# One row ring in the last stage, three shared-expert chunks beside the routing, and one group's choice split over two stages

### What does this kernel compute?

```python
x = layernorm(x + attention(x))                                  # B=2, T=2048, C=512
scores = sqrt(softplus(x @ gate_w.T))
_, idx = top_k(scores + gate_b, 2)
cw = einsum('tk,tke->te', take_along_axis(scores, idx), one_hot(idx, 8))
y = sum(expert(x, w1[e], w2[e], w3[e], cw[:, e]) for e in range(8))   # silu(x w1) * (x w3) * cw, then w2
z = expert(x, sw1, sw2, sw3)                                     # the shared expert
return layernorm(x + y + z)                                      # no scale, no offset
```

### What was edited?

The last stage keeps all rows in one ring of four buffers: `total0` is loaded into a buffer, `total1` is accumulated on it, the shared result is added in place, the rows are normalized in place and stored from there. Before, six buffers held rows (four for sums, two for results). `COMES` sets the order of the chunks and the step at which each is measured: 0, 3, 1, 4, 2, 5, 6, 7; each waits for its own accumulation. Three chunks of the shared expert, not two, are done in `last_lists`, with four `halves` buffers instead of two, so five are left for the end. The wait for the last additions of `routed_experts` moves from GpSimd at its end to SyncE at the start of `finish_tokens`. The last part (5) of the fourth group's choice moves from `mix` to `last_lists`; of the first three groups it comes one slot later.

```diff
+BESIDE_CHUNKS = 3
+HALVES = 4
...
-    LISTED_AFTER = (4, 7, 14, 22)
+    LISTED_AFTER = (4, 7, 14, 21)
...
-                for part, after in enumerate((0, 1, 1, 2, 3, 3) if g == LEFT - 1 else range(6)):
+                for part, after in enumerate((0, 1, 1, 2, 3) if g == LEFT - 1 else (0, 1, 2, 3, 4, 6)):
...
-        self.x1 = [sb(f"x1n{i}", [P, SUB, C], F32) for i in range(2)]
-        self.halves_loaded = [sem(f"s_halves_loaded{i}") for i in range(2)]
+        self.halves = [*keep["halves"], *(sb(f"halves{i}", [P, 2, KC, CH], F16) for i in range(len(LATE), HALVES))]
+        self.halves_loaded = [sem(f"s_halves_loaded{i}") for i in range(HALVES)]
...
+    def load_halves(self, eng, d, j):
+
+        i = j % HALVES
+        eng.dma_start(self.halves[i][:, :, :, :], d["x1_halves"][self.order[j]]).then_inc(self.halves_loaded[i], 16)
...
-            pe.wait_ge(self.halves_loaded[j % 2], (j - len(LATE)) // 2 * 16 + 16)
+
+            pe.wait_ge(self.halves_loaded[j % HALVES], (j // HALVES + (0 if j % HALVES < len(LATE) else 1)) * 16)
...
-    LAST = len(LATE) * sh.UN
-    rt, picks, logits = keep["route"], keep["picks"], keep["logits"]
...
-            for j in range(2):
-                sp.dma_start(sh.x1[j][:, :, :], rows(d["x1"], sh.order[j])).then_inc(sh.x1_loaded[j], 16)
             for stored in keep["halves_stored"]:
                 sp.wait_ge(stored, (NT // SUB - len(LATE)) // 2 * 16)
-            for j in range(2):
+            for j in (0, 1):
+                sp.dma_start(x1[j][:, :, :], rows(d["x1"], sh.order[j])).then_inc(sh.x1_loaded[j], 16)
+            sh.load_halves(sp, d, 2)
+            sh.load_halves(sp, d, 3)
+            for j in range(BESIDE_CHUNKS):
                 sp.wait_ge(sh.up_ready, (j + 1) * sh.UN)
-                sp.dma_start(sh.halves[j][:, :, :, :], d["x1_halves"][sh.order[j + 2]]).then_inc(sh.halves_loaded[j], 16)
-            for j in range(2):
+                sh.load_halves(sp, d, j + HALVES)
                 sp.wait_ge(sh.y_read, (j + 1) * SUB)
-                sp.dma_start(rows(d["total0"], sh.order[j]), sh.x1[j][:, :, :]).then_inc(base_stored, 16)
+                sp.dma_start(rows(d["total0"], sh.order[j]), x1[j % 2][:, :, :]).then_inc(base_stored, 16)
+                if j + 2 < BESIDE_CHUNKS:
+                    sp.wait_ge(base_stored, (j + 1) * 16)
+                    sp.dma_start(x1[j % 2][:, :, :], rows(d["x1"], sh.order[j + 2])).then_inc(sh.x1_loaded[j % 2], 16)
...
+            route_pe(nc, pe, rt, G - 1, ps_r)
...
+            route_dve(nc, dve, rt, logits, keep["logits_copied"], G - 1, (5,), ps_r, NT)
             route_dve(nc, dve, rt, logits, keep["logits_copied"], G, range(5), ps_r, NT)
...
-                if V == sh.UN + 1:
-                    finish(0)
+                if V % sh.UN == 1:
+                    finish(V // sh.UN - 1)
             sh.split_low(dve, LAST - 1)
-            finish(1)
+            finish(BESIDE_CHUNKS - 1)
...
-            for i in range(2):
-                pool.wait_ge(y_added[i], NTILE // 2 * 16)
...
-    EARLY = len(LATE)
+    EARLY = BESIDE_CHUNKS
     FIRST, END = EARLY * sh.UN, NCHUNK * sh.UN
+
+
+    COMES = ((0, FIRST + 2), (3, 3 * sh.UN + 5), (1, 3 * sh.UN + 6), (4, 4 * sh.UN + 5), (2, 4 * sh.UN + 6),
+             (5, 5 * sh.UN + 5), (6, 6 * sh.UN + 5), (7, 7 * sh.UN + 5))
+    RING = 4
+
+    MOVES = 2 * 16
...
-        res = [sb(f"res{i}", [P, SUB, C]) for i in range(2)]
-        x1 = [*sh.x1, *(sb(f"x1n{i}", [P, SUB, C]) for i in range(2))]
-        RING = len(x1)
+        rows_of = [sb(f"rows{i}", [P, SUB, C]) for i in range(RING)]
...
         def to_finish(V):
-            return [j for j in range(EARLY, NCHUNK) if sh.UN * j + 4 == V]
+            return [(p, j) for p, (j, at) in enumerate(COMES) if j >= EARLY and at - 1 == V]
 
         def to_measure(V):
-            return due(V, 5, 1)
+            return [(p, j) for p, (j, at) in enumerate(COMES) if at == V]
 
         def to_scale(V):
-            return due(V, 6, 2)
+            return [(p, j) for p, (j, at) in enumerate(COMES) if at + 1 == V]
...
-            for j in range(EARLY):
-                sp.dma_start(res[j][:, :, :], rows(d["total0"], sh.order[j])).then_inc(res_loaded, 16)
-            for m in range(RING):
-                sp.dma_start(x1[m][:, :, :], rows(d["total0"], sh.order[EARLY + m])).then_inc(x1_loaded[m], 16)
-            for j in range(EARLY + 2, NCHUNK):
-                sp.wait_ge(sh.up_ready, (j - 1) * sh.UN)
-                sp.dma_start(sh.halves[j % 2][:, :, :, :], d["x1_halves"][sh.order[j]]).then_inc(sh.halves_loaded[j % 2], 16)
-                m = j - EARLY
-                if m >= RING:
-                    sp.wait_ge(sh.y_read, (j - RING + 1) * SUB)
-                    sp.dma_start(x1[m % RING][:, :, :], rows(d["total0"], sh.order[j])).then_inc(x1_loaded[m % RING], 16)
+
+            for i in range(2):
+                sp.wait_ge(keep["y_added"][i], keep["n_tiles"] // 2 * 16)
+            for p, (j, _) in enumerate(COMES):
+                if p >= RING:
+                    sp.wait_ge(moved[p % RING], p // RING * MOVES)
+                sp.dma_start(rows_of[p % RING][:, :, :], rows(d["total0"], sh.order[j])).then_inc(moved[p % RING], 16)
+                if p == 3:
+
+                    sp.wait_ge(sh.up_ready, (EARLY + 1) * sh.UN)
+                    sh.load_halves(sp, d, EARLY + 4)
 
         @block.gpsimd
         def _(pool):
 
-            pool.wait_ge(res_loaded, EARLY * 16)
-            for j in range(EARLY):
-                pool.dma_start(res[j][:, :, :], rows(d["total1"], sh.order[j]), accum_op=ALU.add).then_inc(res_added, 16)
-            for m in range(NCHUNK - EARLY):
-
-                pool.wait_ge(x1_loaded[m % RING], (m // RING + 1 + (1 if m % RING < EARLY else 0)) * 16)
-                pool.dma_start(x1[m % RING][:, :, :], rows(d["total1"], sh.order[EARLY + m]), accum_op=ALU.add)\
-                    .then_inc(total_added[m % RING], 16)
+            for p, (j, _) in enumerate(COMES):
+                pool.wait_ge(moved[p % RING], p // RING * MOVES + 16)
+                pool.dma_start(rows_of[p % RING][:, :, :], rows(d["total1"], sh.order[j]), accum_op=ALU.add)\
+                    .then_inc(added[p % RING], 16)
...
-            def root(j):
-                act.wait_ge(var_ready, (j + 1) * SUB)
-                nc.scalar.activation(std[j % 2][:, :, 0], meanvar[j % 2][:, :, 1], ACT.Sqrt, bias=eps[:, :]).then_inc(std_ready, 1)
-
-            def store(j):
-                if j < NCHUNK - 1:
-                    act.wait_ge(out_ready, (j + 1) * SUB)
-                    act.dma_start(rows(out, sh.order[j]), res[j % 2][:, :, :]).then_inc(stored[j % 2], 16)
+            def root(p):
+                act.wait_ge(var_ready, (p + 1) * SUB)
+                nc.scalar.activation(std[p % 2][:, :, 0], meanvar[p % 2][:, :, 1], ACT.Sqrt, bias=eps[:, :]).then_inc(std_ready, 1)
+
+            def store(p, j):
+                if p < NCHUNK - 1:
+                    act.wait_ge(out_ready, (p + 1) * SUB)
+                    act.dma_start(rows(out, sh.order[j]), rows_of[p % RING][:, :, :]).then_inc(moved[p % RING], 16)
                     return
                 for s in range(SUB):
-                    act.wait_ge(out_ready, j * SUB + s + 1)
+                    act.wait_ge(out_ready, p * SUB + s + 1)
                     at = sh.order[j] * CH + s * P
-                    act.dma_start(out[at:at + P, :], res[j % 2][:, s, :]).then_inc(stored[j % 2], 16)
-
-            for V in range(FIRST, END):
-                sh.silu(act, V)
-                if V > FIRST:
+                    act.dma_start(out[at:at + P, :], rows_of[p % RING][:, s, :]).then_inc(moved[p % RING], 16)
...
-            def finish(j):
+            def finish(p, j):
                 dve.wait_ge(sh.down_done, (j + 1) * sh.UN)
-                m = j - EARLY
-                dve.wait_ge(total_added[m % RING], (m // RING + 1) * 16)
-                dve.wait_ge(stored[j % 2], j // 2 * 16)
+                dve.wait_ge(added[p % RING], (p // RING + 1) * 16)
                 for s in range(SUB):
-                    nc.vector.tensor_tensor(res[j % 2][:, s, :], sh.ps_y[s][:, :], x1[m % RING][:, s, :], ALU.add)\
+                    nc.vector.tensor_tensor(rows_of[p % RING][:, s, :], sh.ps_y[s][:, :], rows_of[p % RING][:, s, :], ALU.add)\
                         .then_inc(sh.y_read, 1)
 
-            def measure(j):
+            def measure(p, j):
                 if j < EARLY:
-                    dve.wait_ge(res_added, EARLY * 16)
+                    dve.wait_ge(added[p % RING], (p // RING + 1) * 16)
                 else:
                     dve.wait_ge(sh.y_read, (j + 1) * SUB)
...
+                nc.vector.reciprocal(rstd[p % 2][:, :, :], std[p % 2][:, :, :]).then_inc(rstd_ready, 1)
+                dve.wait_ge(rstd_ready, p + 1)
                 for s in range(SUB):
```

(132 more changed lines are left out.)

### What did one profiled run look like?

How to read it: one execution, slowest core, us unless ns; L and a number is a source line. 1 busy time by engine, 2 the same in 40 slices (tenths; PEclk the granted TensorE clock), 3 DMA queues, 4 the chain that set the end, 5 groups by cost and what they waited for, 6 DMA issues and landing times. The chain is left out here.

```text
span 3642.2 us, 72626 instructions
## 1 busy us (share of the span) xinstructions
PE 3448.3 (95%) x28702; PEld 1532.2 (42%) x28703; DVE 3029.2 (83%) x3331; ACT 2576.5 (71%) x4774; POOL 523.0 (14%) x607
## 2 busy tenths in 40 slices
PE   8949999999999999999999999999999898799968
PEld 5623333333333333333333333333333355577734
DVE  4558999999999999999999999999999356455526
ACT  2206888888888888888888888888888745233322
POOL 3340111001001000100010010001001013455520
PEclk9967999999999999999999999999999998899988
DMA  4562111102101010201111020102101165466685
GB/s 134 150 188 79 37 37 30 23 14 57 27 15 46 25 29 14 57 14 26 34 39 23 15 62 13 23 15 62 23 14 46 47 237 191 119 116 113 114 187 164
DMA packets 123829, 242.07 MB, mean 66 GB/s; under 512 B 29696, under 2 KB 33184, under 8 KB 120448
## 3 DMA queue, kind: packets, MB, share of 16 engines
q1 hardware_dynamic: 71808, 116.89, 11.8%
q0 software_dynamic: 37360, 89.41, 10.5%
q10 hardware_dynamic: 14352, 31.46, 2.4%
HBM read 136.13 MB, written 100.47 MB: 65 GB/s over the span
## 5 line engine op out<-in xcount | busy, mean ns | idle before, releaser
L638 DVE TENSOR_REDUCE blockmax<-ps_m 128x2 f32<-128x1024 f32 x2048 | 2494.1, 1225 | 105.7 <-PE ps_m L532 84.7
L625 ACT ACTIVATE probs<-ps_s 128x512 f32<-128x512 f32 x4096 | 2222.7, 596 | 426.6 <-PE ps_s L564 398.0
L532 PE MATMUL ps_m<-kT,qT 48*128 48x512 f32 x4096 | 1493.7, 458 | 52.3 <-DMA qT<-scratch_q_parts 34.1
L564 PE MATMUL ps_s<-qT,kT 50*128 50x512 f32 x4096 | 1524.6, 450 | 18.3 <-ACT probs L625 18.3
L578 PE MATMUL ps_o<-probs,vs 128*32 128x256 f32 x16384 | 1299.3, 392 | 0.0
L564 PEld LDWEIGHTS ps_s<-qT,kT 50*128 50x128 f32 x4096 | 624.0, 186 | 863.3 <-ACT probs L625 801.3
L578 PEld LDWEIGHTS ps_o<-probs,vs 128*32 128x32 f32 x16384 | 330.6, 108 | 735.7 <-ACT probs L625 362.4
L532 PEld LDWEIGHTS ps_m<-kT,qT 48*128 48x128 f32 x4096 | 598.1, 188 | 92.7 <-DVE blockmax L638 55.7
L421 POOL COPY vs<-v_all 128x256 f32<-128x256 f32 x64 | 25.5, 399 | 2207.5 <-PE ps_o L578 2195.3
L1022 PE MATMUL ps_w<-wo,attnT 128*128 128x512 f32 x256 | 125.3, 637 | 13.3 <-DMA gate<-in_gate_wT 13.3
L1418 POOL DMA_INDIRECT scratch_total<-moe_y,moe_entry x72 | 114.2, 1586 | 145.7 <-ACT moe_y L1526 71.2
(11 more groups left out here) (206 smaller groups left out, 2215.9 us busy)
## 6 DMA issues: line engine op xcount, KB each, us to landing
qT<-scratch_q_parts SPq DMA_DIRECT2D x384, 64.0 KB, 2.2
scratch_q_parts<-stage SPq DMA_DIRECT2D x32, 512.0 KB, 6.2
kT<-scratch_k_parts SPq DMA_DIRECT2D x96, 128.0 KB, 4.7
scratch_total<-zero POOLq DMA_DIRECT2D x36, 256.0 KB, 8.6
xt<-in_xT SPq DMA_DIRECT2D x8, 1024.0 KB, 5.4
scratch_attnT<-result SPq DMA_DIRECT2D x256, 32.0 KB
attnT<-scratch_attnT SPq DMA_DIRECT2D x8, 1024.0 KB, 8.4
x<-in_x SPq DMA_DIRECT2D x32, 256.0 KB, 3.5
```

What stands on the lines that cost most here:

```text
L532: last = nc.tensor.matmul(ps[:, side, :], qT[r][rows, u * P:(u + 1) * P], kT[kr][rows, kb * CH:(kb + 1) * CH], start=True, stop=True)
L564: nc.tensor.matmul(ps_s[q % RING][:, :], kT[r // NCH % 2][rows, s * P:(s + 1) * P], qT[r % NQ][rows, x // 2 * CH:(x // 2 + 1) * CH], start ...
L625: nc.scalar.activation(probs[s % NR][:, j * CH:(j + 1) * CH], ps_s[q % RING][:, :], ACT.Exp).then_inc(probs_ready, 1)
L638: nc.vector.reduce_max(blockmax[rr % 2][:, :, u, kb], ps[:, :, :], AX.X).then_inc(max_scores_read, 1)
```

### What were the times without the change?

| what | us |
|---|---|
| median of 3 runs (lowest to highest) | 3647.26 (3644.06 to 3651.76) |
| the profiled execution, its own time | 3644.04 |
| its span | 3642.2 |
| TensorE busy in the span | 3448.3 (95%) |
| VectorE busy | 3029.2 (83%) |
| `last_lists`: first matmul of the shared expert | 3098.9 |
| `routed_experts`: first TensorE work | 3148.1 |
| `finish_tokens`: its first DMA issue | 3497.05 |
| `finish_tokens`: first matmul | 3497.3 |
| last stretch 3556 to 3620: TensorE busy | 63.88 of 64.00 |

### What happened to the run time?

Run time went down by 0.77%.

The changed kernel takes 3617.44 us (median of 4 runs, 3614.25 to 3626.78) against 3647.66 us of the kernel before (4 runs, 3644.06 to 3651.76): a ratio of 0.9923, with a 95% interval of 0.9907 to 0.994. It is 30 us faster. The profiled execution took 3617.42 us, its span is 3615.6 us (before: 3642.2).

What follows compares the result with a forecast made beforehand. Three stages in a row were taken to set the end. Terms +10.5 - 4 - 16 - 16 = -25.5 us, or -28 to -29 with matmuls run ahead, gave 3618 us, range 3600 to 3636.

Steps and rivals of the forecast that it cites:

- 10.5 us more beside the lists: Stage beside the lists: with a third chunk VectorE finishes near 3154.5, the next stage begins near 3158.6, 10.5 us later.
- 4 less at the seam: Behind the routed experts: TensorE starts about 4.3 us after the last addition's issue, without waiting for its landing; 4 us gain.
- 16 less for a chunk of TensorE work in the last stage: Last stage: one shared chunk fewer, three steps of 5.35 us, takes 16 us of TensorE work away.
- 16 less of TensorE's waits there: Last stage: of some 27 us lost waiting for first rows and a store, about 16 us go.
- 28 or 29 less: Whole kernel: matmuls TensorE can run ahead may hide most of the 3 us at the first rows, so -28 to -29.
- 11 were to stay: Last stage: some 11 us of stall stay, 3 at the first rows and 8 where chunk 5 needs a buffer.
- only changes place: Fourth group's last part, moved by the change: it only changes place; no gain or cost was put on it.
- The other side: Ring of four: if a buffer's turn takes over 30 us, chunks 5 and 7 each stall about 15 us more; near 3650.

### Why the total was right, and which of its terms were off

The prediction summed four terms: 10.5 us more beside the lists, 4 less at the seam (the gap between two stages) behind the routed experts, 16 less for a chunk of TensorE work in the last stage, and 16 less of TensorE's waits there. That makes 25.5 less, which it took up to 28 or 29 less. Measured were 30 us less in the medians and 26.6 less between the two traces. In the traces the terms are 11.7 more beside the lists, 3.3 less at the seam, and 29.2 less in the last stage (32 forecast). What the sum did not have is 7.7 us less in `mix`, the stage in front of the lists. The routing change behind it is worth 4.3 us net of what it adds beside the lists, and the forecast came out as near as it did because this gain, which it did not have, made up for the terms that fell short.

**The main cause of the measured 30 us is the end of the waiting for rows in the last stage, not the work moved out of it.** The stage went from 145.1 to 115.9 us. With only two chunks beside the lists, that is with as much TensorE work in the last stage as before, it still took 122.1 us: 23.0 us less than before. TensorE's waits for VectorE in it fell from 29.6 to 8.4 us. With two chunks the whole kernel took 3618.4 us against 3617.4 with three: the moved chunk is worth about 1 us, which the runs can't tell from nothing. The two-chunk kernel also keeps the change in `mix`, worth some 4 us (below), and the earlier start of the last stage, at most 3.3 us.

**What a term is worth depends on what is already there.** Between the kernel before and the changed one, TensorE was busy for 15.1 us less in the last stage and idle for 14.2 us less, close to the forecast of 16 and 16. Of the some 27 us of waits 11 were to stay, 3 at the first rows and 8 where chunk 5 needs a buffer; 13.6 stayed, 6.2 at the first rows (3.80 and 2.42) and 7.3 at chunk 5 (the other 1.9 us of the changed kernel's waits lie at the stage's end, as before). But the wait at chunk 5 is there only because the third chunk was moved, so the two terms are not independent. Taken one after the other, the new handling of the rows is worth 23.0 us and the moved chunk only 6.2 more. The other order, three chunks beside the lists with the old handling of the rows, was not run.

**Why a chunk of 16 us gave 6.** The prediction priced the moved chunk at TensorE's three steps of 5.35 us, because before TensorE ran without a gap from 3556 on. With a chunk less it reached the rows earlier, and waited: 15.5 us in the changed kernel's last stage against 8.4 us with two chunks. The accumulation for chunk 5 was issued 65.1 us into the stage in both. The chain shows what for, a buffer's turn of store, load and accumulation, 10.20 + 6.08 + 10.15 us plus the issues between them, 26.7 us. A fifth buffer removed this wait, yet shortened the stage by 3.2 us only. So another limit lies within a few us; the runs do not show which.

**Where the 23 us come from.** With the ring of four, but with VectorE waiting for both first accumulations and the order of before, the stage took 131.8 us. So, with two chunks beside the lists, 9.7 us go back to each chunk waiting for its own accumulation and to the new order together; with three chunks the order alone moved the stage by 2.0. The other 13.4 us came with what this kernel still had of the change in this stage: above all the ring of four buffers where six were loaded before, and with it results in place, four `halves` buffers, and each accumulation issued after its own load. By the traces they are: the first accumulations landed 5.6 us earlier, with four loads under way instead of six; the store of the first rows no longer held up the first shared addition, 5.5 us; 2.3 us lie behind it. The wait for that store was free when it was put back by itself (131.7 us with it, 131.8 without): the store, issued at 3531.99, had landed by 3538.47. That the length of the queue does this is read from the landings (an accumulation issued at 3526.35 took 26.8 us, and the store issued at 3541.45 took 11.92 and landed with it); a kernel with six loads ahead and the new waits was not run. So the 13.4 us as a whole are measured, and that they belong to the smaller ring is argued. The Trainium skill, page "DMA: Bandwidth & Descriptors", section "Issuing engines are not separate DMA queues", says that transfers of SyncE, ScalarE and GpSimd run on the same 16 engines and interleave; these two landings agree.

**Beside the lists.** Predicted were +10.5 us, with VectorE's end instead of GpSimd's as the limit and the same seam of 4.3 us behind it. VectorE was the limit, but ended 59.0 us into the stage, not 55.6, and the seam behind it was 1.9 us (from 3150.93 to 3152.87). The stage grew by 11.7, but it began 7.0 us earlier, and it grew by 4.0 only together with `mix`. The step that failed is that the last part of the choice of experts for the fourth group of tokens only changes place, with no term for the later slot of the other groups. In `mix` before, TensorE waited for VectorE in front of all four groups' routing products (small matmuls over what VectorE has picked), with the next tile's work queued behind:

```profile
PE ps_r L765 <- DVE route_excl L845: 12.5, 4, 4.8
```

In the changed kernel these waits are gone from `mix`. With all the routing of `mix` put back as before, `mix` took 189.0 us instead of 180.1 and the next stage 56.3 instead of 60.9, a net 4.3 us that the forecast did not have; the kernel took 3622.6 us, against 3617.4, with medians that carry noise of some us. Of the added 11.7 us the third chunk itself is 2.6 to 6.6: with it the stage took 59.8 to 60.9 us in four executions, without it 57.2, 54.3 and 54.5 in three. Without it GpSimd's gathers held the stage open; with two chunks its last one ended at 3148.7 and the next stage began at 3152.6, where VectorE had been through at 3137.5.

**The seam.** Predicted -4 us: measured 3.3 between the last addition and the first load, and with the wait for the last additions put back on GpSimd the 3.3 us returned. TensorE started 5.1 us after the addition's issue had ended, not 4.3, and got no head start on the loads: its first matmul (3499.86) and the first load (3499.72) come together. How much of it the end sees stays open: in the one execution with the wait put back the end came 0.6 us later, counted from the last addition.

**The other side.** The prediction named a time near 3650 if a buffer's turn took over 30 us. It did not come: the turn in the chain was 26.7 us, and only chunk 5 stood in it for long.

### What carries over to other kernels?

Work moved off an engine shortens a stage only down to the next limit: before pricing it at the engine's own time, price the slowest buffer's turn (here store, load and accumulation, 26.7 us) against the time between its uses. When several transfers are queued at the start of a stage, fewer can beat more buffers: here, by the landings, the first rows came 5.6 us earlier and the store behind them was not held up. That this is the work of the smaller ring alone was not shown, so it is a thing to try. And a product that waits for a long chain on another engine should not stand in front of an in-order engine's remaining work: look at what stands behind it, not only at its own wait (here 12.5 us of such waits in a stage that got 7.7 us shorter without them).

### What did the runs show of the hardware?

Accumulating transfers held the DMA engines about twice as long for their bytes as plain loads. The DMA queues of the kernel before, from 3490 to 3560 us (q0 is GpSimd's, with the accumulations, q1 SyncE's loads):

```profile
q0 software_dynamic: 3275, 6.48, 50.4%
q1 hardware_dynamic: 3456, 8.39, 32.8%
```

Of 70 us, 50.4% for 6.48 MB are 5.4 us per MB on all 16 engines, and 32.8% for 8.39 MB are 2.7 us per MB.

The wait of TensorE for chunk 5's rows cost more than its length. Granted clock (the number behind the five engines' busy times) of the changed kernel, in this wait, behind it, and later:

```profile
3570.00:3577.60 7.60, 0.33 (x2) 0.00 (x0) 3.85 (x7) 3.48 (x6) 0.00 (x0) 0.75 1.07 320
3577.60:3584.60 7.00, 6.94 (x25) 4.32 (x26) 5.78 (x15) 0.98 (x2) 1.28 (x1) 0.78 0.58 190
3584.60:3593.00 8.40, 8.40 (x40) 5.08 (x39) 5.13 (x10) 2.81 (x5) 1.28 (x1) 1.00 1.08 240
```

Behind the wait, eight matmuls of `fin_y` took 3.47 us (3577.66), later 1.87 us (3584.60): 1.6 us on top of the 7.34 us of the wait. The Trainium skill, page "TensorE: Matmul & The Clock Gate", section "Part 1: The HAM clock gate (the "warmup" mystery)", names two clocks, 1.2 GHz for an idle array and 2.4 GHz for a busy one. The granted clock of 0.78 over the second stretch agrees with a switch between the two: the matmuls of this step start 0.42 to 0.43 us apart up to 3580.36, those of the next one, from 3584.67 on, 0.23 to 0.24 us.
